# Moving the splits of the dense weights within the first heads of attention

## What was changed

ScalarE splits pieces 8, 9 and 10 behind the prologue, before slot 0, and piece 11 in slot 1, between its probability halves and its exponentials. Before, it split 8 and 9 at the end of slot 0 and 10 and 11 at the end of slot 1. GpSimd subtracts for 8 and 9 first, as before, and for 10 and 11 once VectorE's last low half of head 0's probabilities is done.

```diff
@@ ScalarE, slot(b, h)
                         split_probs(prev, i)
                 if last:
                     split_context(last)
+                if b == 0 and h == 1:
+                    aw.split_hi(act, EARLY + LATE - 1, wd, stage)
                 if now:
                     exponential(now, 3)
                     exponential(now, 2)
@@
                 place("D")
                 place("E")
                 place("F")
-                if b == 0 and h < 2:
-                    for n in (EARLY + 2 * h, EARLY + 2 * h + 1):
-                        aw.split_hi(act, n, wd, stage)
 
             for n, what in enumerate(PROLOGUE):
                 split(n, what)
+            for n in range(EARLY, EARLY + LATE - 1):
+                aw.split_hi(act, n, wd, stage)
             attention_slots(slot)(act)
@@ GpSimd, slot(b, h)
-                if b == 0 and h < 2:
-                    for n in (EARLY + 2 * h, EARLY + 2 * h + 1):
-                        aw.split_lo_pool(pool, n, wd, stage)
+                if b == 0 and h == 0:
+                    aw.split_lo_pool(pool, EARLY, wd, stage)
+                    aw.split_lo_pool(pool, EARLY + 1, wd, stage)
                 if b == 0 and h == 1:
+                    pool.wait_ge(p_lo, done_of(0, 0))
+                    aw.split_lo_pool(pool, EARLY + 2, wd, stage)
+                    aw.split_lo_pool(pool, EARLY + 3, wd, stage)
                     pool.wait_ge(aw.lo_pool, EARLY - 2 + LATE)
```

## The computation

```python
x = x + 0.5 * _L0_ffn_ref(_layernorm(x), ...)
x = x + _L0_attn_ref(_layernorm(x), w_q, w_kv, w_dense)
x = x + 0.5 * _L0_ffn_ref(_layernorm(x), ...)

# _L0_attn_ref: 16 heads of 128 in 4 groups, causal, b = 8, sq = 512
q = (x @ w_q).reshape(b, sq, GROUPS, HPG, KVC)
k, v = jnp.split(x @ w_kv, 2, axis=-1)
scores = jnp.einsum('bqgpd,bkgd->bgqpk', q, k) * SCALE
probs = jax.nn.softmax(jnp.where(causal, scores, -jnp.inf), axis=-1)
ctx = jnp.einsum('bgqpk,bkgd->bqgpd', probs, v).reshape(b, sq, HEADS * KVC)
return jnp.einsum('bse,eh->bsh', ctx, w_dense)
```

## Where the time went without the edit

| | before |
|---|---|
| median of the timed runs | 2638.76 us |
| the profiled execution's own time | 2639.36 us |
| its span | 2637.5 us |
| PE (TensorE matmul) busy | 2536.8 us, 96% |
| DVE (VectorE) busy | 2157.0 us, 82% |
| ACT (ScalarE) busy | 946.0 us, 36% |
| POOL (GpSimd) busy | 910.4 us, 35% |
| mean granted TensorE clock | 0.989 |

### Its profile

The page is one execution under the profiler, slowest core; times in us unless marked ns, Lnnn a source line. Parts: engine busy times, 40 slices in busy tenths (PEclk is TensorE's granted clock), DMA queues, the critical chain, the costliest instruction groups (busy, mean ns, idle before and its releaser), DMA issues. The chain is left out here.

```text
span 2637.5 us, 45987 instructions
## 1 busy us (share of the span) xinstructions
PE 2536.8 (96%) x14500; PEld 2341.1 (89%) x14500; DVE 2157.0 (82%) x6164; ACT 946.0 (36%) x2546; POOL 910.4 (35%) x1952
## 2 busy tenths in 40 slices
PE   6999999999996999999999999997999999999998
PEld 6999999999995889898888988896899999999997
DVE  6888888888886788888888888886888888888887
ACT  3111101111113677777777777774211011111100
POOL 4332333233224334343434343333423333332321
PEclk9999999999998999999999999998999999999999
DMA  6000000000001454554455455555100000000000
GB/s 192 9 1 1 1 1 1 1 1 1 1 27 56 81 91 91 89 89 84 91 91 88 83 93 88 89 90 121 51 1 9 9 1 9 9 9 1 9 9 9
DMA packets 378738, 117.30 MB, mean 44 GB/s; under 512 B 338560, under 2 KB 377472, under 8 KB 378496
## 3 DMA queue, kind: packets, MB, share of 16 engines
q1 hardware_dynamic: 378496, 114.36, 22.1%
HBM read 26.24 MB, written 4.19 MB: 12 GB/s over the span
## 5 line engine op out<-in xcount | busy, mean ns | idle before, releaser
L555 PE MATMUL ffn_ring<-ffn_mix_weights,ffn_yT 128*128 128x384 f32 x5760 | 1154.9, 341 | 8.1 <-DVE ffn_mix_weights L790 5.8
L555 PEld LDWEIGHTS ffn_ring<-ffn_mix_weights,ffn_yT 128*128 128x128 f32 x5760 | 1007.1, 189 | 58.5 <-DVE ffn_mix_sums L725 15.7
L727 DVE SCALAR_TENSOR_TENSOR ffn_mix_sums<-ffn_ring,ffn_w,ffn_mix_sums 128x384 f32<-128x384 f32 x896 | 550.4, 615 | 241.5 <-PE ffn_ring L555 224.8
L1579 POOL CAST attn_probsT<-attn_turned 128x1024 fp32r<-128x1024 f16 (+3 forms) x512 | 348.5, 723 | 508.1 <-DVE attn_probs L1444 496.9
L605 PE MATMUL ffn_ring<-ffn_out_weights,ffn_avT 128*128 128x512 f32 x1536 | 440.4, 397 | 7.0 <-POOL ffn_avT L1028 4.5
L1512 ACT ACTIVATE attn_exponentials<-attn_exponentials,attn_score_neg_max 128x512 f32<-128x512 f32 (+3 forms) x512 | 285.6, 558 | 169.8 <-DVE attn_score_neg_max L1427 169.6
L605 PEld LDWEIGHTS ffn_ring<-ffn_out_weights,ffn_avT 128*128 128x128 f32 x1536 | 281.2, 188 | 36.2 <-POOL ffn_avT L1028 5.7
L1273 PE MATMUL attn_ctx<-attn_probsT,attn_v 128*128 128x256 f32 (+2 forms) x1536 | 276.1, 329 | 14.9 <-issue 7.8
L1273 PEld LDWEIGHTS attn_ctx<-attn_probsT,attn_v 128*128 128x128 f32 x1536 | 242.1, 190 | 37.3 <-issue 9.3
L1444 DVE SCALAR_TENSOR_TENSOR attn_probs<-attn_exponentials,attn_prob_factor,attn_probs 128x512 f16<-128x512 f32 (+3 forms) x512 | 254.3, 558 | 22.0 <-ACT attn_probs L1521 21.3
L1521 ACT ACTIVATE attn_probs<-attn_exponentials,attn_prob_factor 128x512 f16<-128x512 f32 (+3 forms) x512 | 250.1, 552 | 27.5 <-DVE attn_prob_factor L1437 16.0
(11 more groups left out here) (141 smaller groups left out, 2858.8 us busy)
## 6 DMA issues: line engine op xcount, KB each, us to landing
ffn_mix_stage<-in_L_ffn_q_proj_dram SPq DMA_DIRECT2D x32, 128.0 KB, 2.5
ffn_mix_stage<-in_L_ffn_k_proj_dram SPq DMA_DIRECT2D x32, 128.0 KB, 2.5
ffn_mix_stage<-in_L_ffn_v_proj_dram SPq DMA_DIRECT2D x32, 128.0 KB, 2.9
ffn_out_stage<-in_L_ffn_o_proj_dram SPq DMA_DIRECT2D x16, 256.0 KB, 3.0
attn_turned<-attn_probs SPq DMA_TRANSPOSE x256, 4.0
out_dram<-x SPq DMA_DIRECT2D x8, 512.0 KB, 2.9
x<-in_L_attn_x_dram SPq DMA_DIRECT2D x7, 512.0 KB, 8.1
early_stage<-in_L_attn_w_q_dram SPq DMA_DIRECT2D x4, 512.0 KB, 5.3
```

The lines of the kernel that those rows point to most:

```text
L555: last = pe.matmul(bank[:, 0:QKV], yT[:, t % 2, h, k * P:(k + 1) * P], mix_half(e, wh)[:, k], start=(n == 0), stop=(n == 3 * CK - 1))
L727: dve.scalar_tensor_tensor(into, bank[:, 0:QKV], w[:, t, e:e + 1], into, ALU.mult, ALU.add).then_inc(mix_done, 1)
L1579: pool.tensor_copy(cast(i), landed(n, i).rearrange("p (j h q) -> p j h q", h=HL, q=P)).then_inc(t_cast, 1)
```

## Measured

The edit hardly moved the run time (-0.27%).

| | before | after |
|---|---|---|
| median of the timed runs | 2638.76 us (11 runs, 2637.43 to 2640.71) | 2632.25 us (11 runs, 2628.26 to 2635.51) |
| ratio, after to before | | 0.9973, 95% interval 0.9964 to 0.9982 |
| span of the profiled execution | 2637.5 us | 2631.1 us |
| mean granted TensorE clock | 0.989 | 0.988 |
| DVE busy | 2157.0 us | 2151.3 us |

The account below looks back on a forecast made before the run. The prediction took attention's start as a latency chain that TensorE waits for; 5.7 us and 2.3 us less the exponential's delay gave 7.5 us, with 1 us of clock about 8.5: 2630.3 us, 8 in 10 between 2626.5 and 2635.0.

Parts of the forecast that it names:

- clock bonus: TensorE near attention's start: with shorter waits its granted clock may stay full, counted as 1 us, up to 3.
- The lock-out, 2 x 2.85 us: VectorE's low halves of heads 0 and 1: 4.79 us beside GpSimd's subtractions, 1.94 us without; 5.7 us saved.
- ScalarE's splits off the path, 2.3 us: Dense splits after head 0's factor is ready and before head 1's split go away: about 1.0 and 1.3 us.
- A delay of the first exponential of 0.3 to 0.5 us: Three splits, 3.0 us, in ScalarE's 2.69 us idle before attention's first exponential delay it by 0.3 to 0.5 us.
- The second pair of subtractions "between" the low halves is free: GpSimd's second pair, 5.24 us, follows head 0's low halves and ends about when head 1's start, some 5 us later.
- Time saved here should reach the end: TensorE waits for attention's starting chain and is full only later, so time saved there should reach the kernel's end.
- The rival: Subtractions stretch maxima and projection splits, or the fourth load lands late; the stall only moves: about 2640 us, no separate chance.

## Afterwards

### Why the prediction was right, and where its terms were off

The forecast was 2630.3 us, between 2626.5 and 2635.0, and the kernel took 2632.25 us. In the words of this part, ScalarE scales a head's exponentials by a factor (one over their sum, which VectorE computes) into the high halves of the probabilities, and VectorE subtracts to get their low halves; later TensorE's context product uses both, and its first dense product then uses the weights `w_dense`, whose high halves are ScalarE's splits and whose low halves are GpSimd's four subtractions. The main cause of the gain is that GpSimd's four subtractions for the dense weights no longer run beside the low halves of the first two heads' probabilities: those took 4.79 us per head while GpSimd subtracted and 1.94 us with the change, 5.7 us together. With the subtractions cut to one column (the rest of those low halves set to zero beforehand) and nothing else changed, the old kernel's median fell from 2639.58 to 2632.98 us, and both groups were at 1.94 us. The second cause, 3.4 us, is that ScalarE's splits of these weights left the path: with the subtractions cut to one column in both kernels, the new order brought the first dense product 3.65 us sooner than the old. What was gained was partly lost again to a new lock-out of 1.3 us and to TensorE's clock. The mechanism of both gains was right; that the sum came so close is partly luck. Without its clock bonus it was 7.5 us, and the way to the end of head 1's low halves became 7.8 us shorter, because two misses nearly cancelled: ScalarE's part brought 1.5 us more than counted (3.4 us, against 2.3 less some 0.4 for a delayed exponential), and a loss of 1.3 us was not in the sum.

- **The lock-out, 2 x 2.85 us: right in kind and size.** Both groups of low halves went from 4.79 to 1.94 us.
- **ScalarE's splits off the path, 2.3 us: too small by 1.1 us.** I took the start of the probability halves as bound by the second of the two factor operations. The first two halves need only the first one. Measured from attention's start, head 0's halves began at 15.75 us instead of 17.29, 1.54 us sooner, and head 1's began 0.03 us behind the end of the factor instead of 1.93: 3.4 us together.
- **A delay of the first exponential of 0.3 to 0.5 us, by three splits in front of it: nearly nothing.** It was 0.05 us, which the 1.54 us above already contain (839.26 less 826.98 against 838.68 less 826.45). ScalarE's three splits began as soon as the last projection was split, at 836.41, and took 2.94 us.
- **The second pair of subtractions "between" the low halves is free: the step that failed.** I asked only whether it would overlap the low halves. It overlapped the factor, an operation on 128 x 2 elements, which had to wait until GpSimd was done: 1.48 us instead of 0.17. With small subtractions in the changed kernel it took 0.17 us, and the probability halves behind it started 1.32 us sooner.
- **A clock bonus of 1 us: did not come.** 5.70 + 3.44 - 1.31 = 7.8 us, and head 1's low halves did end 7.80 us sooner, but the first dense product only 7.52 us. The missing 0.3 us lie in TensorE's own rows: 0.4 us were gained in front of the first context product, where a projection took 1.27 us instead of 1.65, and 0.7 us lost behind its start, where the scores took 2.02 us instead of 1.38. TensorE's waits were shorter and the granted clock higher (0.85 instead of 0.66 from 849.2 to 860.2 us, 0.84 instead of 0.55 from 860.2 to 871.0), but it still fell to the lower level at the context product, which took 3.86 us, and 3.80 before; without the one wait that holds GpSimd back the same twelve matmuls took 2.17 us. Why the clock fell in the one and not in the other was not isolated.
- **"Time saved here should reach the end": nearly.** Of 7.5 us at the first dense product 6.9 remained at the end of the span. Where the other 0.6 us went was not isolated.
- **The rival, in which the subtractions stretch the row maxima, or the fourth piece's load comes late, and the stall only moves: it holds for a part.** The load was in time, as ScalarE began that split at 844.56 without a wait. The row maxima, which read PSUM, kept 0.69 us beside GpSimd. The stall did move, but to the factor and at half its size.

Of the two parts of the change, only one has a measured effect. With ScalarE's part alone, so that GpSimd ran its third subtraction at once, the kernel took 2632.21 us, the same as with both (the kernel before took 2639.58 us in these runs). With GpSimd's hold (subtract only when a head's low halves are done) alone it took 2639.51 us, the same as before: the low halves were free, but the fourth piece of weights, its high half and the casts of head 0's turned probabilities came later by as much. Early high halves let GpSimd begin 6.0 us sooner (10.56 us after attention's start, not 16.51), and that alone takes the first two out of the low halves' way. The third, run at once where the hold is left out, holds head 0's factor until it is done, so the low halves come behind it untouched; the fourth falls between the two heads. The hold then swaps a 2.05 us stall of head 0's factor for a 1.31 us stall of head 1's; executions of one kernel differ by more than that (2628.26 to 2635.51 us, with mean granted clocks of 0.992 and 0.985), so the timed runs can't tell the two apart.

The lock-out agrees with what the Trainium skill states in "SBUF — State Buffer", section "Who interferes with whom": VectorE and GpSimd share a port pair as an exclusive lock, which a VectorE instruction wants when it has two inputs in SBUF (the low halves) or runs in a two-port mode, which that section names as open to `tensor_scalar` (the factor). The traces agree with both: 2.756 us for one low half and 1.48 us for the factor beside a subtraction, while the maxima stayed at 0.69 us.

### What to carry to other kernels

When a long GpSimd operation is moved, list every VectorE operation in its new stretch by its kind and its operands, the tiny ones too: one that works from SBUF to SBUF can wait for the rest of the GpSimd instruction however small it is (the factor did, the reciprocal beside it did not). Moving a producer earlier on an idle engine was worth more than holding the consumer back; a hold also delays what hangs on that consumer, here a load, a split and the casts. In a latency-bound start, count a shorter wait as won and the clock as unknown: where it fell differed from trace to trace here.

### What the runs showed of the hardware

- A VectorE `tensor_scalar` on 128 x 2 floats took 0.17 us alone and 1.46 to 2.22 us beside a GpSimd subtraction, ending within 0.03 us of GpSimd's end. A `reciprocal` of the same size, SBUF to SBUF as well, took 0.16 us beside the same subtraction.
- Where several operations of both engines met, they took turns: GpSimd's subtraction of 2.42 us took 2.86 us when one low half went between, and the low halves took 1.45 and 2.76 us where they take 0.75 and 0.61 us alone.
- VectorE's row maxima, which read their scores from PSUM, kept their 0.69 us beside a subtraction.
- GpSimd's casts and VectorE's low halves stretch each other too: 3.50 us for four casts instead of 2.71, and 3.06 us for four low halves instead of 1.94, when they met.
